# Rotary sum of an attention stage taken from VectorE to GpSimd, with two pairs of product tiles and the stacks cleared one at a time

### What does this kernel compute?

```python
qkv = x @ w_qkv.T                       # x: (8, 512, 128), layer-normalised
q, k, v = split into 16 heads of 8
q = q * (cos * scale) + rotate_half(q) * (sin * scale)      # the rotary products and their sum
k = k * (cos / scale) + rotate_half(k) * (sin / scale)
y = ((q @ k.T) * 8**-0.5 * decay_mask) @ v                  # causal, gamma**(t - s)
out = (silu(x @ w_gated.T) * group_norm(y)) @ w_proj.T
```

### What does the change do?

The sum moves from `rope` on VectorE to a new `rope_sum` on POOL, which stands behind POOL's masks of chunk 2 (half 0) and chunk 3 (half 1). `t1` and `t2` become pairs, one for each half, so that VectorE waits only for the sum of the entry before. In step -1 alone, `turn_qk` and `copy_qk` of half 1 stand ahead of the transposes of the next entry. POOL clears `ST[0]` as its first instruction and `ST[1]` behind step -2, and no longer waits for the first normalised entry; the DMA into a stack waits for its own clearing only.

```diff
--- before.py
+++ after.py
@@ -180,8 +180,8 @@
             ST = [alloc(att, f"ST{i}", [P, 2, HG, 2, HT]) for i in range(2)]
             QKT = [alloc(att, f"QKT{i}", [P, 2, 2, HT]) for i in range(2)]
             RP = alloc(att, "RP", [P, 2, NC, 2, C])
-            t1 = alloc(att, "t1", [P, T])
-            t2 = alloc(att, "t2", [P, T])
+            t1 = [alloc(att, f"t1{i}", [P, T]) for i in range(2)]
+            t2 = [alloc(att, f"t2{i}", [P, T]) for i in range(2)]
             QK = [alloc(att, f"QK{i}", [P, 2, NC, C]) for i in range(3)]
             xaT = [alloc(att, f"xaT{i}", [P, T]) for i in range(2)]
             V = [alloc(att, f"V{i}", [P, NC, C]) for i in range(2)]
@@ -373,7 +373,7 @@
                 if m > 1:
                     sp.wait_ge(sc_ready, 16 * (m - 2) + 8 * half + 8)
                 else:
-                    sp.wait_ge(st_zero, 2)
+                    sp.wait_ge(st_zero, m + 1)
                 heads = parts[half].rearrange("(g i) d t -> i d g t", i=HG)
                 for i in range(HG):
                     sp.dma_start(ST[m % 2][ROW * i:ROW * i + HD, half]
@@ -536,9 +536,11 @@
                     scores(n, 0)
                 if behind:
                     mix_v(n - 1, 3)
+                if n < 0 and ahead:
+                    turn_qk(n + 1, 1)
                 if far:
                     front_T(n + 2)
-                if ahead:
+                if now and ahead:
                     turn_qk(n + 1, 1)
                 if now:
                     state(n, 0)
@@ -819,10 +821,13 @@
                     copy_scores(n, 0)
                 if behind:
                     read_y(n - 1)
+                if n < 0 and ahead:
+                    copy_qk(n + 1, 1)
                 if far:
                     copy_T(n + 2)
+                if now and ahead:
+                    copy_qk(n + 1, 1)
                 if ahead:
-                    copy_qk(n + 1, 1)
                     copy_v(n + 1)
                 beside(0, extra)
 
@@ -993,28 +998,19 @@
 
 
                 ps = ready_for(dve, "qk", m, half)
-                if m + half:
-
-                    dve.wait_ge(qk_ready, 2 * m + half)
-                if half == 0 and m > 2:
-
-                    dve.wait_ge(st_ready, 3 * (m - 2))
-                    dve.wait_ge(made["qt"], 2 * (m - 2))
+                if m:
+
+                    dve.wait_ge(qk_ready, 2 * m + half - 1)
                 cs = slice(NC // 2 * half, NC // 2 * (half + 1))
                 v = "p (c j h two) -> p c j h two"
-                tt(t1[:], ps[:], RP[:, 0, cs].rearrange("p c j h -> p (c j h)"), ALU.mult)\
+                tt(t1[half][:], ps[:], RP[:, 0, cs].rearrange("p c j h -> p (c j h)"), ALU.mult)\
                     .then_inc(rope_done, 1)
                 pv = ps[:].rearrange(v, c=NC // 2, j=2, two=2)
-                tv = t2[:].rearrange(v, c=NC // 2, j=2, two=2)
+                tv = t2[half][:].rearrange(v, c=NC // 2, j=2, two=2)
                 sv = RP[:, 1, cs].rearrange("p c j (h two) -> p c j h two", two=2)
                 for odd in (0, 1):
                     tt(tv[:, :, :, :, odd], pv[:, :, :, :, 1 - odd], sv[:, :, :, :, odd], ALU.mult)\
                         .then_inc(rope_done, 1)
-                dve.wait_ge(rope_done, 6 * m + 3 * half + 3)
-                flat = "p (c j h) -> p c j h"
-                tt(QK[m % 3][:, :, cs].rearrange("p j c h -> p c j h"),
-                   t1[:].rearrange(flat, c=NC // 2, j=2), t2[:].rearrange(flat, c=NC // 2, j=2),
-                   ALU.add).then_inc(qk_ready, 1)
 
             def mask(n, c):
 
@@ -1295,6 +1291,19 @@
                 pr = PR[:, (4 * c + i) % 8]
                 tt(pr, pr, CAUS[:].to_broadcast([P, HG, P]), ALU.mult).then_inc(p_pool, 1)
 
+            def rope_sum(m, half):
+
+                pool.wait_ge(rope_done, 6 * m + 3 * half + 3)
+                if half == 0 and m > 2:
+
+                    pool.wait_ge(st_ready, 3 * (m - 2))
+                    pool.wait_ge(made["qt"], 2 * (m - 2))
+                cs = slice(NC // 2 * half, NC // 2 * (half + 1))
+                flat = "p (c j h) -> p c j h"
+                tt(QK[m % 3][:, :, cs].rearrange("p j c h -> p c j h"),
+                   t1[half][:].rearrange(flat, c=NC // 2, j=2),
+                   t2[half][:].rearrange(flat, c=NC // 2, j=2), ALU.add).then_inc(qk_ready, 1)
+
             def root_and_shift(ready, k, rs, ve, mean, i, done):
 
 
@@ -1332,11 +1341,15 @@
                 if now:
                     mask(n, 2, 2)
                     mask(n, 2, 3)
+                if far:
+                    rope_sum(n + 2, 0)
                 beside(2, extra)
 
                 if now:
                     mask(n, 3, 2)
                     mask(n, 3, 3)
+                if far:
+                    rope_sum(n + 2, 1)
                 beside(3, extra)
 
             def kernel_terms():
@@ -1479,17 +1492,15 @@
                 low_x(B + n + 1, 1 - p)
                 exps(B + n + 1)
 
+            nc.gpsimd.memset(ST[0][:], 0.0).then_inc(st_zero, 1)
             pool.wait_ge(half_set, 1)
             layer_root(0)
-            pool.wait_ge(a_xn, 1)
-            for v in ST:
-                nc.gpsimd.memset(v[:], 0.0).then_inc(st_zero, 1)
             for v in VE:
                 nc.gpsimd.memset(v[:], 0.0).then_inc(ve_zero, 1)
             nc.gpsimd.memset(EULER[:], float(np.e)).then_inc(euler_set, 1)
             pool.wait_ge(euler_set, 1)
-
             step(-2)
+            nc.gpsimd.memset(ST[1][:], 0.0).then_inc(st_zero, 1)
             step(-1)
             pool.wait_ge(late_in, LATE)
             for n in range(B - 1):
```

### What does the profiler show before the change?

The page is one execution under the profiler, slowest core; times in us unless marked ns, Lnnn a source line. Parts: engine busy times, 40 slices in busy tenths (PEclk is TensorE's granted clock), DMA queues, the critical chain, the costliest instruction groups (busy, mean ns, idle before and its releaser), DMA issues.

```text
span 768.7 us, 15037 instructions
## 1 busy us (share of the span) xinstructions
PE 724.5 (94%) x5148; PEld 576.9 (75%) x5148; DVE 626.7 (82%) x1372; ACT 436.3 (57%) x861; POOL 353.2 (46%) x343
## 2 busy tenths in 40 slices
PE   5699999896989999999999999999999999999996
PEld 3587777774768788788878877878788788878785
DVE  3478887887868889898989888987878697878776
ACT  1565554463646666766666656665565665656553
POOL 6376665678684256977765644441112020211200
PEclk7799999997999999999999999999999999999999
DMA  7333222250101010101011010101010101001050
GB/s 193 75 79 66 58 49 63 57 172 3 56 0 57 1 55 1 55 0 55 0 55 55 0 56 1 56 1 56 0 57 1 56 1 56 35 21 55 1 150 15
DMA packets 20217, 35.05 MB, mean 46 GB/s; under 512 B 3136, under 2 KB 12352, under 8 KB 17984
## 3 DMA queue, kind: packets, MB, share of 16 engines
q1 hardware_dynamic: 20160, 34.31, 14.9%
HBM read 27.88 MB, written 6.42 MB: 45 GB/s over the span
## 4 chain that ended last, share of the span: by engine, by line
PE 81%; POOL 6%; DVE 6%; issue 5%; ACT 1%; DMA 0%; DVEq 0%; POOLq 0%; ACTq 0%
PE bank L616 62%; PE bank L483 4%; PE bank L511 4%; PE bank L441 2%; PE bank L455 1%; PE bank L467 1%; PE bank L504 1%; DVE PR L1025 1%; DVE hf L1170 1%; POOL PR L1296 1%; DVE hlo L1175 1%; PE bank L647 1%; PE bank L492 1%; POOL rows L1367 1%; PE bank L588 1%
## 5 line engine op out<-in xcount | busy, mean ns | idle before, releaser
L922 ACT ACTIVATE sa<-bank 128x512 f32<-128x512 f32 x256 | 152.5, 596 | 200.8 <-PE bank L616 196.9
L1170 DVE TENSOR_TENSOR hf<-bank,sa 128x512 f32<-128x512 f32 x256 | 176.2, 688 | 87.7 <-PE bank L616 66.1
L1175 DVE TENSOR_TENSOR hlo<-hf,hhi 128x512 fp32r<-128x512 f32 x256 | 182.3, 712 | 0.0
L895 ACT ACTIVATE hhi<-hf 128x512 fp32r<-128x512 f32 x256 | 159.8, 624 | 10.4 <-DVE hf L1170 9.5
L616 PE MATMUL bank<-xhi,W1hi 128*128 128x512 f32 x256 | 109.1, 426 | 6.2 <-POOL xlo L1426 6.2
L1296 POOL TENSOR_TENSOR PR<-PR,CAUS 128x512 f32<-128x512 f32 x64 | 87.1, 1382 | 50.6 <-ACT PR L808 50.6
L616 PE MATMUL bank<-hhi,W2hi 128*128 128x512 f32 x256 | 100.9, 394 | 1.0 <-DVE hlo L1175 1.0
L616 PE MATMUL bank<-xhi,W3hi 128*128 128x512 f32 x256 | 101.4, 396 | 0.4 <-DVE hf L1170 0.3
L616 PE MATMUL bank<-xhi,W1lo 128*128 128x512 f32 x256 | 101.3, 396 | 0.0
L616 PE MATMUL bank<-xhi,W3lo 128*128 128x512 f32 x256 | 101.3, 396 | 0.0
L616 PE MATMUL bank<-xlo,W3hi 128*128 128x512 f32 x256 | 100.9, 394 | 0.0
(11 more groups left out here) (136 smaller groups left out, 1190.2 us busy)
## 6 DMA issues: line engine op xcount, KB each, us to landing
GB<-gate_rows SPq DMA_DIRECT2D x16, 1024.0 KB, 4.6
parts<-QKT SPq DMA_DIRECT2D x16, 256.0 KB, 2.4
ST<-parts SPq DMA_DIRECT2D x64, 64.0 KB
X<-x SPq DMA_DIRECT2D x8, 256.0 KB, 5.3
ST<-w SPq DMA_DIRECT2D x2, 1024.0 KB, 7.3
out<-X SPq DMA_DIRECT2D x8, 256.0 KB, 6.0
RP<-rope SPq DMA_DIRECT2D x1, 1024.0 KB, 5.5
gate_rows<-GS SPq DMA_DIRECT2D x16, 8.0 KB, 1.3
```

The lines of the kernel that those rows point to most:

```text
L895: nc.scalar.activation(hs[k % 4][0][:], hf[k % 2][:], ACT.Copy)\
L922: nc.scalar.activation(sa[k % 2][:], bank[k % 2][:], ACT.Silu)\
L1170: tt(hf[k % 2][:], bank[2 + k % 2][:], sa[k % 2][:], ALU.mult)\
L1175: tt(hs[k % 4][1][:], hf[k % 2][:], hs[k % 4][0][:].bitcast(F32), ALU.subtract)\
```

### How fast was the old version?

| what | value |
|---|---|
| median of 3 runs | 770.0 us (769.73 to 770.32) |
| the profiled execution | 770.67 us, span 768.7 us |
| busy share of the span | TensorE 94%, VectorE 82%, ScalarE 57%, POOL 46% |
| busy in 80 to 100 us, of 20 us | TensorE 18.03, VectorE 17.77, ScalarE 10.04, POOL 13.50 us |
| busy in 0 to 20 us, of 20 us | TensorE 11.37, VectorE 7.29, ScalarE 3.73, POOL 13.09 us |
| granted TensorE clock, share of full speed | 0.70 in 0 to 20 us, 0.79 in 20 to 40 us, 1.00 from 40 to 160 us |

### Did it help?

Change in run time: -0.96%.

The kernel takes 763.23 us (median; 762.12 to 763.41) where the one before takes 770.16 us in the same session: a ratio of 0.9904, 95% interval 0.9892 to 0.9917, so 6.4 to 8.3 us faster.

What follows compares the result with a forecast made beforehand. TensorE was taken to set the pace of a steady step, held up twice by VectorE; 7.5 us from five steps and about 2.5 us at the start, together 10 us, gave 760 us, range 755.5 to 765.5 us.

Steps and rivals of the forecast that it cites:

- Both waits of TensorE go: Steady attention step: TensorE's idle time behind VectorE's rotary sums, 0.75 + 1.05 = 1.8 us, goes.
- POOL has room for two sums a step: POOL in a steady step: two sums, 2.51 us by a mask's time, fit behind gaps of 2.75 and 2.15 us.
- 1.5 us a step, after some collision with the group norm: Steps 1 to 5: up to 1.8 us less some given back to VectorE's SBUF-to-SBUF norm work; 5 x 1.5 = 7.5 us.
- The start gives 2.5 us: Second entry at the start: earlier clearing of the first stack wins about 2.5 of TensorE's 4.01 us idle.

Runs made afterwards that it cites:

- this part alone: Kernel before plus the start only: stacks cleared one by one, half 1 first, POOL sums for entries 0 and 1; 769.06 us against 770.84 us.
- the steady part alone: Kernel before plus POOL sums from entry 2 on, clearing and order of the start as before; 765.23 us, ratio 0.9931.

### Why was the prediction right, and where its size was off?

**The outcome and its cause.** The kernel went from 770.2 to 763.2 us because the rotary sum left VectorE, where it stood ahead of work that TensorE waits for (0.98 us in each of five attention steps), and because POOL no longer clears both stacks before it scales the second batch entry (2.53 us once in the profiled pair, about 1.9 us over the traces). The forecast was 760 us with a range of 755.5 to 765.5 us; direction and range held, and the time lies 3.2 us above its centre, 2.6 us of it by the steps and the rest by the start.

**Both waits of TensorE go: right.** Before, it idled 0.75 us ahead of a state product and 1.05 us ahead of the next scores, both behind a sum on VectorE. After, neither has idle time ahead.

**POOL has room for two sums a step: right.** Each takes 1.27 us, close to the 1.25 us taken from a mask of that size, and POOL still idles 0.94 and 1.21 us ahead of the masks that follow.

**1.5 us a step, after some collision with the group norm: right in kind, too large.** It is this term of the sum that was mis-sized: 0.98 us, so 4.9 us over five steps in place of 7.5. The forecast took 1.8 us of idle time off TensorE and gave 0.3 us back for POOL's sums meeting the group norm; TensorE paid 1.11 us of new idle time for that. Two instructions on 128x1 elements went from 0.14 and 0.22 us to 0.84 and 1.19 us. The first now comes while POOL still masks chunk 2 (with the earlier sum gone, VectorE is there earlier), the second while POOL does the sum. They hold VectorE 1.67 us longer (0.70 + 0.97), the second rotary half starts that much later, and TensorE, which needs its bank for the transposes, waits. VectorE's masks show the account: from the mask of chunk 3 to the next mask of chunk 2 took 13.72 us before and takes 12.49 us, a gain of 1.23 us; from chunk 2 to chunk 3 took 5.71 us and takes 5.96 us, a loss of 0.25 us. So the whole gain of a step is that of the first sum; that of the second was eaten by the held instructions.

Two runs together show the cause. With the group norm put behind the second rotary half, and POOL's work and order untouched, the idle time went, a step took 17.3 us, and the kernel 758.45 us: TensorE had waited for what the norm delayed, and not for POOL's load. With the norm left in place and the sum cut to 16 columns, the second instruction was back at 0.22 us, TensorE's idle time at 0.15 us, a step at 17.49 us, and the kernel at 758.5 us in a single run: the norm delayed the rotary half because POOL's sum held it.

The Trainium skill, in "SBUF — State Buffer", section "SBUF: two separate sides", states that VectorE and GpSimd share one pair of ports as an exclusive lock, held for a whole instruction, which a VectorE instruction with two SBUF inputs also needs against a GpSimd one that reads SBUF. The traces agree: the held instructions, of one element per partition, ran on to the end of POOL's (76.94 us against 76.92 us, and 78.17 against 78.16); with the norm moved, the rotary products, which read PSUM, kept 0.75 us beside POOL's sum; and beside a clearing, which only writes, the sum on VectorE took 0.69 us (13.81 us, before).

The price stood in the trace before, where POOL's masks already held an instruction of the same norm:

```profile
93.74 2.50 POOL L1296 TENSOR_TENSOR PR<-PR,CAUS 128x512 f32<-128x512 f32 x2 [0.70 <-ACT PR L808]
...
95.32 0.93 DVE L1049 SCALAR_TENSOR_TENSOR group<-group 128x1 f32<-128x1 f32 x1
```

It ended at 96.25 us, POOL's masks at 96.24 us; a like one took 0.22 us at 81.25 us, where POOL stood idle. The sum itself, still on VectorE, was held too: 1.38 us beside a mask.

**The start gives 2.5 us: right in its mechanism, nearer 1.9 us in size.** TensorE had idled 4.01 us for the second entry. That entry was normalised from 13.8 us on (20.7 before), but the transposes of half 1, now ahead, need a sum of POOL and a copy first, so the entry's own transposes came only 2.45 us earlier and the first scores 2.53 us. The other traces show that this pair lies high: with the new start the first scores came at 30.17, 30.67 and 30.83 us, with the old one at 32.70 and 32.24 us, so 1.9 us apart in the mean, and the granted clock between 26 and 28 us went with it (1.00, 0.50, 0.50; 0.50, 0.80). With this part alone the kernel took 769.06 us against 770.84 us (1.0 to 2.5 us), with the steady part alone 765.23 us (4.0 to 6.6 us): the parts add up, and 4.9 and 1.9 us make nearly all of the 6.9 us between the medians.

**The rest of the sum, and what stays open.** Of the idle time ahead of TensorE's instructions 1.80 us went and 1.11 us came, which makes 0.69 us; the step gained 0.98 us. Measured from start to start, the sum closes, since a group of matmuls that waits for nothing begins before the one ahead of it has ended (the state product after at 76.77 us, the gate product until 76.93 us):

| TensorE, from the start of one group to the start of the next (us) | before | after | gain |
|---|---|---|---|
| gate product to state product | 1.78 | 0.86 | 0.92 |
| state product to scores of chunk 3 | 0.42 | 0.31 | 0.11 |
| value product behind those scores to the transposes | 1.01 | 2.19 | -1.18 |
| output projection to the next scores | 2.12 | 0.99 | 1.13 |

So the old waits were worth 2.16 us and not the 1.8 us of the forecast, and the new one cost 1.18 us and not 0.3 us; that the two errors pull opposite ways was luck. With the norm moved, the step gained just those 2.16 us (19.43 to 17.27 us). Open is what ends a lead of 7.40 us at the last scores as 7.2 us in the spans, and what decides when the clock comes up.

### What carries over to other kernels?

Work moved from VectorE to GpSimd is paid a second time by VectorE instructions that start while GpSimd is at work and are held: here those with two SBUF inputs, and a small TENSOR_SCALAR with one (0.77 us in place of 0.17, to the end of a mask). The price is the rest of GpSimd's instruction, not the size of its own, so a 128x1 instruction cost 1.2 us. Not held were those that read PSUM, nor the batch-norm statistics (0.86 us for four beside a mask, 0.87 us with POOL idle). Before such a move, look in the trace for VectorE instructions that already end with one of GpSimd's, list what VectorE will do while GpSimd works, and put there what reads PSUM; here that reordering alone took the kernel from 763.2 to 758.45 us. A gain forecast from idle time that goes is to be checked against the next thing that TensorE will then wait for.

### What did the runs show of the hardware?

A clearing on POOL held one VectorE instruction and let another pass. While POOL cleared the second stack, an instruction on 128x4 elements of one SBUF tensor took 3.60 us, where its median is 0.17 us; it began 0.12 us before POOL's preceding sum ended, and did not get in between the two:

```profile
18.48 3.60 DVE L986 TENSOR_SCALAR veps<-mv 128x4 f32<-128x4 f32 x1
```

Here nothing waited for it. In the kernel before, the same instruction took 0.40 us and ended at 11.99 us, where the first of POOL's two clearings did (8.45 and 3.51 make 11.96 us): there it did get in between two. The rotary sum, with two SBUF inputs, took its usual 0.69 us beside POOL's clearings:

```profile
13.81 0.69 DVE L1015 TENSOR_TENSOR QK<-t 128x512 f32<-128x512 f32 x1
```

The granted TensorE clock also came up at different times in kernels with the same start: between 26 and 28 us it was 1.00 (2.4 GHz) with the whole change and 0.50 (1.2 GHz) with the start changed alone and with the norm moved. From 18 to 26 us TensorE had been busy for 6.14, 5.72 and 5.72 us. The three issue the same instructions up to there, and the first scores came at 30.17, 30.67 and 30.83 us.
